# Half of the row loads of a DLRM tower are issued by ScalarE instead of SyncE

**Profile.** How to read it: one execution, slowest core, us unless ns; L and a number is a source line. 1 busy time by engine, 2 the same in 40 slices (tenths; PEclk the granted TensorE clock), 3 DMA queues, 4 the chain that set the end, 5 groups by cost and what they waited for, 6 DMA issues and landing times. The chain is left out here.

```text
span 991.8 us, 13168 instructions
## 1 busy us (share of the span) xinstructions
PE 937.6 (95%) x3088; PEld 578.9 (58%) x3088; DVE 885.6 (89%) x831; ACT 577.7 (58%) x709; POOL 750.9 (76%) x516
## 2 busy tenths in 40 slices
PE   0598999999999999999999999999999999999999
PEld 0255666665666665656666666566666566666665
DVE  2387999999999999899999999999999989999982
ACT  1254566666656666665556666655666666555644
POOL 6376888888888888888888888888888888876520
PEclk9899999999999999999999999999999999999999
DMA  5998777777788777767887777778877776788000
GB/s 157 193 208 183 168 160 160 170 171 165 166 181 186 164 167 160 165 146 161 181 185 158 169 164 160 160 162 179 187 162 166 162 161 148 162 182 184 5 1 0
DMA packets 56244, 155.32 MB, mean 157 GB/s; under 512 B 17575, under 2 KB 34631, under 8 KB 39848
## 3 DMA queue, kind: packets, MB, share of 16 engines
q1 hardware_dynamic: 46536, 150.43, 68.8%
q0 software_dynamic: 8192, 2.11, 2.6%
q10 hardware_dynamic: 1504, 2.64, 0.8%
HBM read 148.82 MB, written 6.30 MB: 156 GB/s over the span
## 5 line engine op out<-in xcount | busy, mean ns | idle before, releaser
L412 POOL TENSOR_TENSOR plow<-pfull,phigh 128x1024 fp32r<-128x1024 f32 x192 | 457.7, 2400 | 108.3 <-ACT phigh L512 107.7
L814 PE MATMUL banks<-whole,w_whole 128*128 128x512 f32 x768 | 364.2, 597 | 4.0 <-DVE whole L681 3.9
L401 POOL DMA_INDIRECT gathered<-in_tables,rows_now x256 | 245.4, 959 | 79.5 <-issue 39.6
L512 ACT CAST phigh<-pfull 128x1024 fp32r<-128x1024 f32 x192 | 201.3, 1048 | 92.9 <-DVE pfull L681 80.2
L681 DVE TENSOR_TENSOR pfull<-xsh,banks 128x1024 f32<-128x1024 f32 x192 | 230.5, 1214 | 5.2 <-ACT banks L497 5.2
L681 DVE TENSOR_TENSOR whole<-xsh,banks 128x1024 f32<-128x1024 f32 x192 | 232.9, 1213 | 0.0
L814 PEld LDWEIGHTS banks<-whole,w_whole 128*128 128x128 f32 x768 | 145.6, 190 | 119.7 <-issue 104.9
L814 PE MATMUL banks<-phigh,w_high 128*128 128x512 f32 x384 | 191.1, 498 | 3.1 <-POOL plow L412 3.1
L512 ACT CAST dhigh<-banks 128x1024 fp32r<-128x1024 f32 x128 | 129.5, 1012 | 107.1 <-DVE banks L681 107.1
L681 DVE TENSOR_TENSOR banks<-xsh,banks 128x1024 f32<-128x1024 f32 x128 | 156.7, 1224 | 34.7 <-ACT banks L497 34.7
L690 DVE TENSOR_TENSOR dlow<-banks,dhigh 128x1024 fp32r<-128x1024 f32 x128 | 156.4, 1222 | 13.1 <-ACT dhigh L512 9.7
(11 more groups left out here) (65 smaller groups left out, 607.5 us busy)
## 6 DMA issues: line engine op xcount, KB each, us to landing
xsh<-x_scratch SPq DMA_DIRECT2D x512, 256.0 KB, 7.2
xall<-x_scratch SPq DMA_DIRECT2D x128, 64.0 KB, 1.8
x_scratch<-gathered SPq DMA_DIRECT2D x128, 48.0 KB
gathered<-in_tables,rows_now POOLq DMA_INDIRECT x256
pfull<-in_w_split ACTq DMA_DIRECT2D x2, 640.0 KB, 4.7
wt_sb<-in_wt SPq DMA_DIRECT2D x2, 512.0 KB
w_whole<-in_w_whole ACTq DMA_DIRECT2D x2, 384.0 KB, 6.3
whole<-in_w0a ACTq DMA_DIRECT2D x1, 256.0 KB, 2.9
```

The costliest lines, as they stand in the source:

```text
L401: pool.indirect_dma_start(out=gathered[s][:, n * EMBED:(n + 1) * EMBED], out_offset=None, in_=tables, in_offset=bass.IndirectOffsetOnAxis( ...
L412: nc.gpsimd.tensor_tensor(plow[k][:, :, :], pfull[:, k, :, :], phigh[k][:, :, :], ALU.subtract).then_inc(low["P"], 1)
L512: nc.scalar.copy((phigh if kind == "P" else dhigh)[k][:, :, :], full).then_inc(high[kind], 1)
L814: last = nc.tensor.matmul(y, w, z, start=start and m == 0, stop=stop and m == len(terms) - 1)
```

**Timings so far.**

| | before |
|---|---|
| median of 3 runs | 995.77 us (995.27 to 997.6) |
| the profiled execution | 993.76 us, span 991.8 us |
| TensorE matmul busy | 937.6 us (95%) |
| VectorE busy | 885.6 us (89%) |
| ScalarE busy | 577.7 us (58%) |
| GpSimd busy | 750.9 us (76%) |
| SyncE's row loads | xsh x512 of 256.0 KB, 7.2 us to landing; xall x128 of 64.0 KB, 1.8 us |
| longest group of SyncE's waits | L368 for VectorE's whole product: 271.1 us in 30 waits |
| granted TensorE clock | 0.995 |

**Task.**

```python
e = jnp.stack([tbl_0[ids[:, 0]], ..., tbl_31[ids[:, 31]]], axis=1)   # (1024, 32, 16)
x0 = h = x
for i in range(3):
    z = (x0[:, :, None, :] * h[:, None, :, :]).reshape(B, F * G, E)
    y = relu(einsum('oc,bce->boe', Ws[i], z) + bs[i][None, :, None])   # 128 maps
    x_keep, h = (y[:, :64], y[:, 64:])       # the last layer keeps all of y
...
# the sums of the kept maps over E, with dense_ctx, go through 272 -> 512 -> 256 -> 1
```

**Change tried.** The four quarters of `xall` and `xsh` are divided: SyncE keeps issuing the loads of quarters 0 and 1, ScalarE issues those of quarters 2 and 3. The loads, their sizes and the semaphores that they raise stay the same. `load_upper` has the same waits that SyncE's `feed` has, and it is called at fixed places in ScalarE's program.

```diff
+LOWER, UPPER = (0, 1), (2, 3)
...
-                        for q in range(GROUPS):
+                        for q in LOWER:
                             sp.dma_start(xall[s][q * FIELDS:(q + 1) * FIELDS, :], every_field[c]
...
-                    for q in range(GROUPS):
+                    for q in LOWER:
                         sp.dma_start(
                             xsh[s][q * FIELDS:(q + 1) * FIELDS, b * BLOCK:(b + 1) * BLOCK, :],
...
+            def load_upper(c, s, i, blocks, first=False):
+
+                for b in blocks:
+                    if b == 0:
+                        act.wait_ge(scratch_written[s], 16 * GROUPS * (i + 1))
+                    if not first:
+
+                        g = last_made(2, b)
+                        act.wait_ge(made[KIND[g]], number(2, c - 2, g) + 1)
+                    if b == 0:
+                        for q in UPPER:
+                            act.dma_start(xall[s][q * FIELDS:(q + 1) * FIELDS, :], every_field[c]
+                                          ).then_inc(xall_loaded[s], 16)
+                    for q in UPPER:
+                        act.dma_start(
+                            xsh[s][q * FIELDS:(q + 1) * FIELDS, b * BLOCK:(b + 1) * BLOCK, :],
+                            shifted_rows(SHIFTS[q][b], BLOCK)[c],
+                        ).then_inc(xsh_loaded[s][b], 16)
...
                 relu(h2[HALF:MAPS, :], y1[0:HALF, :], bias[1][0:HALF, :]).then_inc(h2_ready, 1)
+                if not first and not last:
+                    load_upper(c + 1, 1 - s, i + s, [BLOCKS - 1])
                 split = split_in_order(2)
                 relu(kept01[s][HALF:MAPS, :], y1[HALF:MAPS, :], bias[1][HALF:MAPS, :]
                      ).then_inc(kept1_ready, 1)
                 if not first:
                     after_layer2(c - 1, 1 - s)
+                ahead = not (isinstance(c, int) and c + 2 >= CHUNKS)
                 for g in split[:3]:
                     take_high(2, c, g)
+                    if ahead and g == last_made(2, 0):
+                        load_upper(c + 2, s, i + 1, [0])
+                if ahead:
+                    load_upper(c + 2, s, i + 1, [1])
                 if last:
                     round_top("wt2")
                 if not last:
                     after_layer0(c + 1, 1 - s)
                 for g in split[3:]:
                     take_high(2, c, g)
-
+                    if ahead and g == last_made(2, 2):
+                        load_upper(c + 2, s, i + 1, [2])
+
+            load_upper(0, 0, 0, range(BLOCKS), first=True)
             copy_x(0, 0, 0)
             take_mid_high(0)
+            load_upper(1, 1, 0, range(BLOCKS), first=True)
             after_layer0(0, 0)
```

**After the run.** Change in run time: +9.6%.

The changed kernel takes 1090.14 us as the median (1090.05 to 1090.58) against 995.58 us, the median of four runs: a ratio of 1.0957, with a 95% interval from 1.0944 to 1.0969. It is 94.6 us slower.

What follows compares the result with a forecast made beforehand. VectorE, together with TensorE, sets the pace at 28.26 us a chunk; the new wait makes it 11.07 + 6.85 + 13.9 = 31.8 us. Thirty chunks add 107 us, giving 1098 us, range 1055 to 1130.

Steps and rivals of the forecast that it cites:

- ScalarE's 40% of idle time: In the steady stage ScalarE idles some 40% of the span, but its work stands in a fixed order.
- The first part: In each steady chunk, from VectorE's mid product to the complete scratch write: 11.07 us.
- late block-3 loads: Block-3 loads issued late by ScalarE may slow the scratch write a little; no time given.
- The second part: ScalarE's stretch from the complete scratch write, through issues, casts and relus, to VectorE's dlow: 6.85 us a chunk.
- 1.74 put down: Four issues behind ScalarE's wait, two loads of xall and two of xsh: 1.74 us, as on SyncE.
- the 0.9 us for block 1: Two block-1 issues on ScalarE, between the phigh cast and the relus, were to add 0.9 us.
- The third part: In each steady chunk, from the dlow subtraction to VectorE's next mid product: 13.9 us.
- slip by 3.6 us: VectorE's dlow, from 530.13 to 533.7, waiting for ScalarE's dhigh cast; VectorE cannot win this back.
- The sum: The three stretches of the loop through ScalarE and VectorE give 31.8 us a chunk against 28.26.
- The start: At the kernel's start, two issuing engines may gain 1 or 2 us.
- The way to the other side: ScalarE's wait over on arrival, issues fit idle time, shorter start: near 991 us; chance of over 0.3% faster 0.03.

**Why the prediction was right.**

**The main cause.** ScalarE works in a fixed order, and the change put a wait for a scratch write, with four DMA issues behind it, between two rounding casts. That closes a loop through VectorE: its mid product is rounded by ScalarE and subtracted by GpSimd, behind which the last gather stands in GpSimd's order; then comes the scratch write, then ScalarE's four issues, a cast, three relus and the `dhigh` cast, then VectorE's `dlow` and, 13.9 us on, its next mid product. The loop takes 31.49 us where a chunk took 28.26. With the wait for the scratch write alone added to the kernel before, it took 1007.9 us as against 994.6 without; with the wait and only the four issues behind it, 1065.7 us. With the loads of `xall` given back to SyncE, ScalarE's eight other issues kept and none of them behind that wait, it took 998.4 us, and with four of these eight at the same place in the order as in the change, but with nothing to wait for, 1002.1 us. So neither eight issues as such nor their place makes the loss, but the wait with the issues behind it: 71.1 of the 94.6 us. With ScalarE's two loads of `xall` kept as well these two versions took 1045.9 and 1164.6 us: there the loads stood close ahead of ScalarE's copy of `xall`, and that copy waited for them, 110.4 and 166.7 us in all. In a steady chunk of the changed kernel no such wait shows, as its `xall` is loaded earlier.

**ScalarE's order, not its load.** The prediction said that ScalarE's 40% of idle time would not help, as its work stands in a fixed order. Right: it was idle for 47% of the span afterwards, and still the `phigh` cast, whose input stood ready before 544, started at 548.16. The Trainium skill, "PSUM — Partial Sum Buffer", section "Engine vs sequencer instructions", says that ScalarE's queue is strictly first in, first out; by that rule, this trace agrees, with 4.28 us of idle time ahead of a cast that could have run.

**The first part, from mid product to complete write.** It was put at 11.07 us, the figure of one chunk of the kernel before, and measured 11.54; over 21 steady chunks the medians are 10.8 us before and 11.6 after. The prediction let late block-3 loads slow the write "a little" and put no time to it. In the version with the wait and only the four issues behind it, in which block 3 is left on SyncE, the part was 10.58 us. The last gather started at 530.90 there and SyncE could write at 534.02, 3.12 us on; in the changed kernel it started at 538.72 and the write at 542.82, 4.10 us on. ScalarE's block-3 loads, issued from 538.09 on, are in flight then; in the changed kernel from 538 to 543 ScalarE's DMA queue (packets, MB, share of 16 engines) has ten times the share of the gathers' queue, which has 4.5%:

```profile
q10 hardware_dynamic: 96, 0.52, 46.9%
```

The two versions with `xall` back on SyncE bear on this. The first issues block 3 on ScalarE at 522.94, close ahead of the last gather; the second issues it only from 529.13 on. Their last gather and the scratch write behind it, in this order:

```profile
523.13 0.96 POOL L402 DMA_INDIRECT gathered<-in_tables,rows_now  x1
527.63 1.89 SPq L351 DMA_DIRECT2D x_scratch<-gathered  x4
```

```profile
525.03 0.96 POOL L402 DMA_INDIRECT gathered<-in_tables,rows_now  x1
527.56 1.90 SPq L351 DMA_DIRECT2D x_scratch<-gathered  x4
```

That is 4.50 us against 2.53 (medians 4.6 and 2.5), so the write can start sooner where ScalarE's block-3 loads are not close ahead of the gather. In the version with all ten loads moved, which issues block 3 about 1.3 us earlier behind the mid product than the first of these two, the median is 3.3 us, as before the change. So it is likely that these loads hold up the gather, depending on the moment of their issue, but no run moved block 3 alone.

Ten loads on ScalarE cost 94.6 us, the four of block 0 and `xall` alone 71.1, so 23.5 us belong to the other six. In the steady chunks they cost 1.0 us each (medians 31.6 and 30.6), 0.8 of it in the first part (11.6 and 10.8), which makes some 29 us; the first two chunks take 58.1 us in the changed kernel as against 63.0 in the version with four loads, which gives 5 us back.

**The second part, ScalarE's.** It was put at 6.85 us and measured 6.05. The four issues behind the wait took 2.02 us as against 1.74 put down, a figure read from SyncE. The mis-sized term is the 0.9 us for block 1: it was added to the path and cost nothing there. Both issues (548.32 to 549.12) ran under the cast that had started at 548.16 and took 1.04 us, and the relu followed at 549.24: in these rows ScalarE issues DMAs while the instruction ahead of them still runs. Behind the wait nothing was running (the cast ahead had ended at 543.89), so the four issues cost their full 2.02 us.

**The third part.** It was put at 13.9 us and measured 13.90: VectorE waits for nothing from `dlow` to the mid product. The prediction also had VectorE slip by 3.6 us and win nothing back. It waited 3.73 us ahead of `dlow` and won back some 0.5 us ahead of layer 2, where it was idle for 0.47 us as against 0.99 before; 3.2 us are left, the same that the loop gives.

**The sum.** 31.8 us a chunk predicted, 31.49 measured; there are two errors of opposite sign, +0.8 in ScalarE's part, for the block-1 issues above all, and -0.5 in the first part. The prediction wrote 30 x 3.6 = 107 us; that product is 108, and 107 comes from 31.8 less 28.26. The 1098 us that it gave are 102 us over the kernel before; 94.6 were measured. That the time came this close owes something to luck, as the two errors partly cancel.

**The start.** One or two microseconds were to be won with two engines issuing. VectorE's first wait for `xsh` fell from 14.5 to 13.8 us, and its first mid product came at 33.14 us as against 33.80, so 0.7 us were won. The Trainium skill, "DMA: Bandwidth & Descriptors", section "Issuing engines are not separate DMA queues", says that starting DMAs on several engines only saves the time of starting them. The trace agrees as far as it goes: the same 155.3 MB were moved, and `xsh` landed in 7.2 us before and in 7.0 (SyncE) and 8.0 us (ScalarE) after, so hardly sooner from two engines.

**The way to the other side.** The prediction's path to a faster kernel, 991 us, needed ScalarE's wait to be over when it arrives. It was not: ScalarE came to it at 543.9 and could issue at 546.14. Even with no issue of ScalarE's behind the wait and `xall` back on SyncE, the kernel took 998.4 us.

**The rest of 3.7 us.** That version's steady chunk is as long as before, 28.25 us. Its trace has most of the loss at the start: its first mid product comes at 37.98 us as against 33.80, and from there to the last one it takes 880.1 us as against 878.8. SyncE issued the first `xall` loads from 20.44 us on, ScalarE its first eight `xsh` loads from 20.50 on, and the copy of x ran at 27.93 us as against 23.29. That ScalarE's loads held up these of `xall` is argued from the times alone.

**What stays open.** How much each of the six loads outside the wait adds to the 23.5 us, and why the gather would be held up by block-3 loads that are issued 3.5 us or more behind the mid product and not by those issued 2.7 us behind it.

**What to carry to other kernels.**

A DMA issue handed to a compute engine brings its waits into that engine's order; ask which semaphore each issue waits for, and whether that semaphore hangs, through other engines, on work behind the same point. If it does, the chain around it is a loop, and where it is longer than what set the pace before, its length is the new period, however idle the engine is on average. Put such an issue where its wait is surely over and the data isn't needed soon, and leave on the idle queue engine whatever has a late producer or an early consumer: here the loads of `xall`, whose copy came a little over 3 us behind the issue once they were moved.

**What the runs showed that was not expected.**

- An issue on ScalarE right behind the start of a cast is hidden: 0.80 us of issues under a cast of 1.04 us put off nothing, while four issues of 1.76 to 1.80 us under the same cast put off the next by 1.08 to 1.12 us.
- A small load landed late where larger ones had been issued shortly ahead of it, on either engine. With all ten of ScalarE's loads moved later, its 64 KB loads of `xall`, issued behind SyncE's `xsh` loads, took 6.1 us against 1.8 us from SyncE, which had issued its share ahead of its own `xsh` loads. With ScalarE's blocks 2 and 3 issued shortly before, such a load took 8.8 us from ScalarE and 5.1 us from SyncE, and 5.1 us again when SyncE issued all of `xall`. In the changed kernel, where both issue `xall` at the same time and ahead of block 0, it took 2.0 us from either.
- What that costs depends on how soon the data is needed. With the `xall` loads back on SyncE the kernel was faster by 47.5 us (998.4 against 1045.9) in the one version, and by 162.5 us (1002.1 against 1164.6) in the other.
